# Box attention with its initial block merged in, later norms laced into its steps, V copied by ScalarE and its bias folded

## The chip, the cores and the metric

One NeuronCore of a Trainium2 chip runs the whole program in one launch. The metric is the device time of an execution in microseconds. Before the change it is 2660.81 us, the median of three runs (2659.33 to 2668.29). Everything is float32 except three small tables.

## The reference

The program is a stack of four layers, each an attention and a feed-forward part, over x of 32 sequences of 64 rows and 128 features (2048 rows). The change touches the first attention alone:

```
x = x + box_attention(layernorm(x), ctx, ctx, boxes)

emb = box_relational_embedding(boxes)      # sin/cos of 100*log of relative centres and sizes
g   = relu(einsum('bnmd,hd->bhnm', emb, Wg) + bg)          # 16 heads
q, k, v = xn @ Wq.T + bq, ctx @ Wk.T + bk, ctx @ Wv.T + bv # 16 heads of 64
a   = q k^T / sqrt(64)
mn  = softmax(log(clip(g, 1e-6)) + a)
out = (mn @ v) @ Wo.T + bo
```

As each row of mn sums to one, the bias of V adds bv @ Wo.T to every row of the output. The norm has no gain; the next layer begins with a norm of the sum.

## The kernel before, in words

The 2048 rows are 16 tiles of 128 rows (two sequences each), and 4 groups of 4 tiles. A norm (class `Norm`) is done for a group at once, in six parts on four engines: `centre` (VectorE: sum, subtraction), `square` (ScalarE), `variance` (VectorE), `root` (GpSimd: power -0.5), `scale` (VectorE), `turn` (TensorE: four transposes) and `keep` (ScalarE: copy into xnT).

The attention has two program blocks, one behind the other with a barrier between. The first, `box_start`, loads everything, does the norms of all four groups, and prepares the gate: `near_j` holds the box centres of all tiles on all partitions (matmuls of 4 rows, line 344, and ScalarE copies, line 297); GpSimd lays out `spread` (line 330); VectorE makes `waves_j` and `sizes` (lines 398 to 409). The gate's angles of a tile come from class `Nearness`: `compare` (VectorE, lines 210 to 214), `log` (ScalarE, line 219), `reduce` (VectorE, lines 229 to 235) and `sine` (ScalarE, line 241).

The second block runs `step(i)` for i from -1 to 16 on each engine; the order of the steps is written out by hand, and semaphores join the engines. In step i, the softmax of tile i, the projections and the gate of tile i+1, the output of tile i-1, and the angles of tiles i+2 and i+3 are worked on:

- TensorE: scores of i (line 692), values of i-1 (706), projection of k and q of i+1 (497), of v of i (544), output of i-1 (552), gate of i+1, first half (507, 509), turn of the probabilities of i (565), gate of i+1, second half. A norm's turn comes ahead of the gate.
- VectorE: maximum of i (580), subtraction (583), bias of k and of q of i+1 (575), product with the gate (599), sum (602), reciprocal (604), scaling (606), bias of v (610), x plus output of i-1 (615), norm, reduce of i+2, compare of i+3.
- ScalarE: copy of oT (713), exponential (652), a norm's square (131), relu of the gate of i+1, first half (641), copy of the turned probabilities (660), relu, second half, sine of i+2, logarithm of i+3. Sine, logarithm and exponential each load a table.
- GpSimd: a norm's power (145).

Step i = -1 adds bo to all of x (line 593). In this block the norms of the next layer are done too, for the groups that are finished (three of four).

## Time and profile before

The profile is of one execution, which took 2667.84 us by itself; its span, from the first to the last instruction, is 2666.0 us.

| | us |
|---|---|
| median of three runs | 2660.81 |
| the profiled execution, its span | 2667.84, 2666.0 |
| busy TensorE matmul, weight load | 2426.3 (91%), 1654.5 (62%) |
| busy VectorE, ScalarE, GpSimd | 1834.2 (69%), 1668.9 (63%), 1076.6 (40%) |
| first block of the box attention | 0 to 40.78 |
| its steps, to the last sum into x | 40.78 to 315.13 |
| the seven parts behind it | 315.13 to 2666.0 |

The engines are named PE (TensorE's matmuls), PEld (its weight loads), DVE (VectorE), ACT (ScalarE), POOL (GpSimd) and SP (the engine that issues loads). In a timeline row stand the start and the duration in us, the engine, the line of the kernel, the operation, output and inputs, how many instructions were merged into the row, and in brackets the idle time before it and what ended that. Busy shares are means over parts with different limits.

### The profile page before, as it was taken

Reading aid. Unit: us, or ns where it says so; the run is one execution under the profiler, and the core shown is the slowest. Engines: PE = TensorE matmul, PEld = TensorE weight load, DVE = VectorE, ACT = ScalarE, POOL = GpSimd, SP = SyncE. Lnnn points to the kernel's source line nnn. Section 1 sums busy time; section 2 is a strip of 40 time slices with the busy share of each in tenths; the row PEclk is TensorE's granted clock in tenths of the full one; section 3 lists DMA queues with packets and bytes.
Section 4 is the critical chain, followed back from the end, with each engine's and each line's share of the span. In section 5 each row is a group of like instructions: output and inputs, shape, how many; then the busy total and the mean of one; then the engine's idle time right before and its main releaser. Section 6 shows DMA issues by size and latency. Waiting matters only on the chain.

```text
span 2666.0 us, 60525 instructions
## 1 busy us (share of the span) xinstructions
PE 2426.3 (91%) x25552; PEld 1654.5 (62%) x25552; DVE 1834.2 (69%) x2644; ACT 1668.9 (63%) x2097; POOL 1076.6 (40%) x634
## 2 busy tenths in 40 slices
PE   5999899988778999689999999999999999999986
PEld 4999767766555556455665665665665665665653
DVE  6899512245775444678888888888888888888862
ACT  3666434333323112378888888888888888888873
POOL 1000000000000000277676667766767766767750
PEclk9999899998877999899999999999999999999998
DMA  4000110002000000000000001000100010000000
GB/s 141 2 2 2 45 29 1 1 1 74 1 1 1 1 0 1 17 2 2 2 11 26 10 2 35 10 2 2 35 10 2 2 35 10 1 2 2 2 6 12
DMA packets 36188, 36.02 MB, mean 14 GB/s; under 512 B 8500, under 2 KB 31692, under 8 KB 35020
## 3 DMA queue, kind: packets, MB, share of 16 engines
q1 hardware_dynamic: 35192, 32.04, 4.0%
q8 instruction: 204, 3.34, 0.5%
q14 instruction: 64, 0.52, 0.1%
q10 hardware_dynamic: 728, 0.11, 0.0%
HBM read 31.09 MB, written 1.05 MB: 12 GB/s over the span
## 4 chain that ended last, share of the span: by engine, by line
POOL 30%; issue 26%; PE 1%; POOLq 0%; ACT 0%; DVE 0%
POOL lt_rotated L1523 15%; POOL lt_scaled L1529 7%; POOL lt_p L1547 7%; POOL lt_xs L1539 1%; PE lt_psC L1444 1%; PE lt_psC L1452 0%; POOLq L1528 0%; PE lt_psC L1416 0%; ACT lt_gl L1598 0%; DVE lt_hT L1707 0%; POOLq L1522 0%; POOLq L1311 0%; PE lt_psD L1405 0%; PE lt_psC L1461 0%; DVE x_rows L1768 0%
## 5 line engine op out<-in xcount | busy, mean ns | idle before, releaser
L1529 POOL TENSOR_TENSOR lt_scaled<-lt_rotated,lt_norms 128x1024 f32<-128x1024 f32 x192 | 371.6, 1957 | 338.4 <-ACT lt_norms L1592 338.4
L1523 POOL TENSOR_TENSOR lt_rotated<-lt_straight,lt_crossed 128x1024 f32<-128x1024 f32 x192 | 451.3, 2372 | 25.9 <-DVE lt_crossed L1691 24.7
L145 POOL TENSOR_TENSOR ln_rstd<-ln_var,minus_half_sb 128x4 f32<-128x4 f32 x32 | 34.6, 1083 | 906.0 <-DVE ln_var L139 906.0
L1547 POOL TENSOR_TENSOR lt_p<-lt_p,lt_rsum 128x1024 f32<-128x1024 f32 x96 | 182.7, 1903 | 107.6 <-DVE lt_rsum L1748 107.6
L1697 DVE TENSOR_REDUCE lt_norm_sums<-lt_squares 128x32 f32<-128x2048 f32 x96 | 218.6, 2277 | 0.0
L2018 DVE SCALAR_TENSOR_TENSOR x_rows<-psY,route_weights,x_rows 128x128 f32<-128x128 f32 x256 | 72.1, 345 | 194.6 <-PE psY L1953 193.7
L1352 PE MATMUL lt_psA<-bank,lt_xs 128*128 128x512 f32 x384 | 194.3, 629 | 4.3 <-issue 2.2
L1988 ACT ACTIVATE hT<-psH,w_l_b 128x512 f32<-128x512 f32 x160 | 108.9, 688 | 141.2 <-PE psH L1945 138.0
L1369 PE MATMUL lt_psD<-bank,lt_xs 128*128 128x512 f32 x384 | 180.6, 593 | 2.4 <-DVE lt_p L1737 2.4
L1734 DVE TENSOR_REDUCE lt_rmax<-lt_psD 128x16 f32<-128x1024 f32 x96 | 117.6, 1225 | 93.2 <-PE lt_psD L692 93.2
L1352 PE MATMUL lt_psB<-bank,lt_xs 128*128 128x512 f32 x384 | 181.2, 594 | 0.4 <-issue 0.4
L1746 DVE TENSOR_REDUCE lt_rsum<-lt_p 128x16 f32<-128x1024 f32 x96 | 116.8, 1217 | 87.5 <-ACT lt_p L1633 87.5
L1416 PE MATMUL lt_psC<-lt_oT,bank 128*128 128x256 f32 x768 | 173.8, 379 | 0.9 <-ACT lt_gl L1598 0.9
L1444 PE MATMUL lt_psC<-lt_xn,lt_w 128*128 128x512 f32 (+1 forms) x288 | 145.2, 629 | 14.9 <-ACT lt_xn L1624 4.3
L1416 PEld LDWEIGHTS lt_psC<-lt_oT,bank 128*128 128x128 f32 x768 | 142.2, 190 | 19.0 <-issue 1.7
L1581 ACT COPY lt_oT<-lt_psC 128x1024 f32<-128x1024 f32 x96 | 96.4, 1004 | 90.1 <-PE lt_psC L706 90.1
L1574 ACT COPY lt_qT<-lt_psA 128x1024 f32<-128x1024 f32 x96 | 96.8, 1008 | 64.9 <-PE lt_psA L1398 63.8
L706 PE MATMUL lt_psC<-lt_pT,lt_v 64*64 64x64 f32 x6144 | 111.6, 220 | 23.4 <-ACT lt_rstd L1612 16.7
L1398 PEld LDWEIGHTS lt_psA<-ident_sb,lt_scaled 128*128 128x128 f32 x768 | 89.4, 141 | 69.6 <-issue 57.4
L1352 PEld LDWEIGHTS lt_psB<-bank,lt_xs 128*128 128x128 f32 x384 | 73.5, 192 | 94.0 <-issue 94.0
L1369 PEld LDWEIGHTS lt_psD<-bank,lt_xs 128*128 128x128 f32 x384 | 72.8, 190 | 93.5 <-issue 90.9
L1953 PEld LDWEIGHTS psY<-bank,hT 128*128 128x128 f32 x1024 | 121.5, 196 | 12.9 <-issue 12.9
(323 smaller groups left out, 5741.9 us busy)
## 6 DMA issues: line engine op xcount, KB each, us to landing
bank<-in_L_Wqkv SPq DMA_DIRECT2D x6, 1536.0 KB, 8.1
bank<-in_L_Wo SPq DMA_DIRECT2D x6, 512.0 KB, 9.7
bank<-in_L_ffn_w SPq DMA_DIRECT2D x1, 2048.0 KB
lt_w<-in_L_W SPq DMA_DIRECT2D x6, 341.0 KB
w_l_W<-in_L_ffn_W SPq DMA_DIRECT2D x3, 512.0 KB, 5.2
x_rows<-in_x SPq DMA_DIRECT2D x4, 256.0 KB, 4.0
ctxT_sb<-in_ctxT SPq DMA_DIRECT2D x1, 1024.0 KB, 5.8
w_l_w<-in_L_ffn_W SPq DMA_DIRECT2D x2, 512.0 KB
```

Source lines behind the costliest of these rows:

```text
L706: last = nc.tensor.matmul(ps[h2 * S:h2 * S + S, to:to + S], v[rows, at:at + S], pT[rows, of_p:of_p + S], start=True, stop=True)
L1352: last = nc.tensor.matmul(ps[:, c * GRP:(c + 1) * GRP], seen_by(n), wqkv[l % 2][:, at:at + GRP], start=True, stop=True)
L1369: last = nc.tensor.matmul(psD[:, c * GRP:(c + 1) * GRP], seen_by(n), wqkv[layer_of(n) % 2][:, at:at + GRP], start=True, stop=True)
L1416: last = nc.tensor.matmul(psC[:, GRP:GRP + 2 * P], wo[g // NG % 2][:, h, :], oT[pair % 2][:, h, :], start=(h == 0), stop=(h == HP - 1))
L1444: last = nc.tensor.matmul(psC[0:rows, which * GRP:(which + 1) * GRP], w1[l % 2][:, at:at + rows], xn[:], start=True, stop=True)
L1523: nc.gpsimd.tensor_tensor(rotated[:, which, :], straight[:, which, :], crossed[:, which, :], ALU.add).then_inc(sig("qk_rotated").sem, 1)
L1529: nc.gpsimd.tensor_tensor(v3(scaled[:, which, :], H), v3(rotated[:, which, :], H), cols(norms[:, which * H:(which + 1) * H]), ALU.mult).th ...
L1547: nc.gpsimd.tensor_tensor(v3(p[:], H), v3(p[:], H), cols(rsum[:]), ALU.mult).then_inc(sig("p_ready").sem, 1)
L1697: nc.vector.tensor_reduce(norm_sums[:, :, 0], squares[:].rearrange("p w (h e) -> p (w h) e", h=H), AX.X, ALU.add).then_inc(sig("norms_summ ...
L1734: nc.vector.tensor_reduce(rmax[:], v3(psD[:], H), AX.X, ALU.max).then_inc(sig("max_ready").sem, 1)
L1746: nc.vector.tensor_reduce(rsum[:], v3(p[:], H), AX.X, ALU.add).then_inc(sig("sum_ready").sem, 1)
L1953: last = nc.tensor.matmul(psY[:, e % 2, t * P:(t + 1) * P], hT[:, e % 2, m, t * P:(t + 1) * P], w2[:, e, m, :], start=(m == 0), stop=(m == ...
```

## The change

The two blocks become one. `box_start` is replaced by a class `Features`, whose parts each engine runs ahead of its steps. Of the norms before the attention only that of the first group is done there; those of groups 1 to 3 are centred in steps 0, 1 and 2, have their variance in the step behind and their turn in the one behind that. `norm_step` gives the six norms of the block their steps. A norm's variance moves from the end of VectorE's step to the place ahead of line 599.

V's bias leaves VectorE: v is copied from PSUM by ScalarE, between square and relu. TensorE multiplies bv with Wo in step 0 (`fold_bias`), VectorE copies the resulting row, TensorE spreads it over all partitions in step 1, and VectorE adds it to bo. The sum is added to x by VectorE for group 0 (step 2) and by GpSimd for the other groups, in place of the one addition at step -1. The loads are put in another order, with x of group 0 third, and the context in two parts. The spread matmuls are done two ahead of the first turn, and six between the first q projection and the first scores; the second compare comes last in VectorE's start.

```diff
+    def loads(self, sp):
+        load(sp, "ends", t["ends"][:], d["box_ends"])
+        load(sp, "rows", t["rows"][:], d["box_rows"])
+        load_x(0)
...
+        load(sp, "l0k", k.ctxT[:, 0:GRP], d["ctxT"][:, 0:GRP])
...
+    def on_scalar(self, act, psA, psC):
+        act.wait_ge(*sig("sizes_ready").got(1))
+        nc.scalar.activation(self.logs[:], self.logs[:], ACT.Ln).then_inc(sig("size_logs").sem, 1)
+        norm.square(act, 0)
+        spread(0)
+        spread(1)
+        geo.log(act, 0)
+        norm.keep(act, 0, 0, tiles_of(psC[:, GRP:2 * GRP]))
+        act.wait_ge(*sig("size_angles").got(1))
+        nc.scalar.activation(self.waves[:], self.angles[:], ACT.Sin).then_inc(sig("size_waves").sem, 1)
+        geo.sine(act, 0)
+        spread(2)
+        spread(3)
+        geo.log(act, 1)
+        for n in range(4, 8):
+            spread(n)
...
+    def on_gpsimd(self, pool):
+        pool.wait_ge(*sig("halves_set").got(1))
+        norm.root(pool, 0)
+        self.landed(pool, "near_weights", "eye2")
+        nc.gpsimd.tensor_tensor(t["spread"][:].rearrange("p c h i -> p (c h) i"),
...
+    def spread_sums(self, pe, n, ps):
+        c, at = n % 2, n // 2 * GRP
+        if n > 3:
+            pe.wait_ge(*sig("near_ready").got(n - 1))
...
+    def on_vector(self, dve, add_k_bias, add_q_bias):
...
+        norm.centre(dve, 0, 0)
...
+        norm.variance(dve, 0)
...
+        norm.scale(dve, 0)
+        dve.wait_ge(*sig("near_ready").got(2))
+        geo.compare(dve, 0)
...
+        geo.reduce(dve, 0)
+        self.landed(dve, "l0k", "l0q")
+        add_k_bias(0)
+        add_q_bias(0)
...
+        nc.vector.tensor_tensor(sizes[:], own[:], other[:], ALU.add).then_inc(sig("waves_laid").sem, 1)
+        geo.compare(dve, 1)
...
         def norm_step(i, after):
-            n = (i - after - TPG) // TPG
-            return n if (i - after) % TPG == 0 and 0 <= n < NG - 1 else None
+            starts = (None, 0, 1, 2, TPG, 2 * TPG, 3 * TPG)
+            return starts.index(i - after) if i - after in starts else None
...
             @block.scalar
                     if norm_step(i, 1) is not None:
                         norm.square(act, norm_step(i, 1))
+                    if is_unit(i):
+                        act.wait_ge(*sig("v_proj").got(i + 1))
+                        act.wait_ge(*sig("o_ready").got(i))
+                        nc.scalar.copy(v[:], psB[:]).then_inc(sig("v_ready").sem, 1)
                     if is_unit(i + 1):
                         relu(i + 1, 0)
...
             @block.tensor
+                def fold_bias():
+                    landed("l0o")
+                    pe.wait_ge(*sig("near_ready").got(8))
+                    for h in range(HP):
+                        last = nc.tensor.matmul(psC[0:1, 0:D], bv[:, h:h + 1], wo[:, h, :], start=(h == 0),
+                                                stop=(h == HP - 1))
+                    last.then_inc(sig("bias_folded").sem, 1)
...
+                first.spread_sums(pe, 0, psA)
+                first.spread_sums(pe, 1, psA)
+                first.landed(pe, "ident")
+                norm.turn(pe, 0, lambda i: psC[:, GRP + i * P:GRP + (i + 1) * P])
+                norm.kept(pe, 1)
+                pe.wait_ge(*sig("near_ready").got(2))
                 schedule(step)
...
             @block.vector
+                    if norm_step(i, 1) is not None:
+                        norm.variance(dve, norm_step(i, 1))
                     if is_unit(i):
                         dve.wait_ge(*sig("p_exp").got(i + 1))
...
-                    if is_unit(i):
-                        dve.wait_ge(*sig("v_proj").got(i + 1))
-                        dve.wait_ge(*sig("o_ready").got(i))
-                        nc.vector.tensor_tensor(v[:], psB[:], bv[:], ALU.add).then_inc(sig("v_ready").sem, 1)
+                    if i == 0:
+                        dve.wait_ge(*sig("bias_folded").got(1))
+                        nc.vector.tensor_copy(bv_row[:], psC[0:1, 0:D]).then_inc(sig("row_ready").sem, 1)
...
-                    if norm_step(i, 1) is not None:
-                        norm.variance(dve, norm_step(i, 1))
+                    if i == 2:
+                        dve.wait_ge(*sig("bias_totalled").got(1))
+                        dve.wait_ge(*sig("x_added").got(2))
+                        nc.vector.tensor_tensor(x[:, 0:TPG, :], x[:, 0:TPG, :], bo[:].unsqueeze(1).to_broadcast(
+                            [P, TPG, D]), ALU.add).then_inc(sig("rows_biased").sem, 1)
...
             @block.gpsimd
+                first.on_gpsimd(pool)
+                for n in range(1, 2 * NG - 1):
                     norm.root(pool, n)
+                    if n < NG:
+                        pool.wait_ge(*sig("bias_totalled").got(1))
+                        pool.wait_ge(*sig("ln_centred").got(n + 1))
+                        rows = x[:, n * TPG:(n + 1) * TPG, :]
+                        nc.gpsimd.tensor_tensor(rows, rows, bo[:].unsqueeze(1).to_broadcast([P, TPG, D]),
+                                                ALU.add).then_inc(sig("bias_added").sem, 1)
```

## Rows read from the trace of the kernel before

**Rows 1.** Busy time by engine in stretches; columns in the first line.
```profile
core 0: us, PE busy (x) PEld busy (x) DVE busy (x) ACT busy (x) POOL busy (x), PEclk, DMA share, GB/s
...
65.63:304.94 239.31, 232.77 (x3497) 213.07 (x3497) 208.68 (x313) 143.95 (x235) 3.16 (x3) 0.99 0.01 2
...
65.63:68.40 2.77, 2.77 (x13) 2.77 (x14) 2.67 (x6) 0.77 (x1) 0.00 (x0) 0.50 0.00 0
```

**Rows 2.** Timeline of TensorE's weight loads, turn of the probabilities, line 565.
```profile
65.63 1.57 PEld L565 LDWEIGHTS l_psD<-ident_sb,l_p 128*128 128x128 f32 x8 [3.30 <-DVE l_p L606]
...
114.38 0.86 PEld L565 LDWEIGHTS l_psD<-ident_sb,l_p 128*128 128x128 f32 x8 [0.22 <-DVE l_p L606]
130.18 0.86 PEld L565 LDWEIGHTS l_psD<-ident_sb,l_p 128*128 128x128 f32 x8 [0.22 <-DVE l_p L606]
146.99 0.91 PEld L565 LDWEIGHTS l_psD<-ident_sb,l_p 128*128 128x128 f32 x8
163.18 0.91 PEld L565 LDWEIGHTS l_psD<-ident_sb,l_p 128*128 128x128 f32 x8
```

**Rows 3.** Timeline of VectorE in an ordinary step.
```profile
110.31 1.23 DVE L599 SCALAR_TENSOR_TENSOR l_p<-l_g,l_p 128x1024 f32<-128x1024 f32 x1 [0.87 <-ACT l_p L652]
...
114.25 1.22 DVE L610 TENSOR_TENSOR l_v<-l_psB,l_bv 128x1024 f32<-128x1024 f32 x1
```

**Rows 4.** Timeline of ScalarE in the same step.
```profile
102.40 1.15 ACT L641 ACTIVATE l_g<-l_psA,l_bg 128x128 f32<-128x128 f32 x4 [1.67 <-PE l_psA L509]
...
109.22 1.06 ACT L652 ACTIVATE l_p<-l_p 128x1024 f32<-128x1024 f32 x1
114.39 1.14 ACT L641 ACTIVATE l_g<-l_psA,l_bg 128x128 f32<-128x128 f32 x4 [4.12 <-PE l_psA L509]
```

**Rows 5.** Timeline of TensorE and VectorE, spread matmuls, first projections and scores.
```profile
3.89 14.02 PE L344 MATMUL bf_ps<-bf_rows,bf_pick 4*128 4x512 f32 x16 [3.89 <-DMA bf_rows<-in_box_rows]
...
40.81 3.75 PE L497 MATMUL l_psB<-ctxT_sb,l_wk 128*128 128x128 f32 x16 [1.08 <-PEq L259]
...
46.47 1.23 DVE L575 TENSOR_TENSOR l_qT<-l_psA,l_bq 128x1024 f32<-128x1024 f32 x1 [0.44 <-PE l_psA L497]
...
47.76 1.05 PEld L692 LDWEIGHTS l_psD<-l_kT,l_qT 64*64 64x64 f32 x64 [1.52 <-issue]
```

**Rows 6.** The four loads of x: issue to landing, in one tile's view.
```profile
DMA to landing us min/median/max: 3.2/4.0/4.8
```

**Rows 7.** Timeline of VectorE in the first block.
```profile
11.67 0.42 DVE L376 TENSOR_SCALAR bf_turns<-bf_logs,bf_size_phase 128x64 f32<-128x64 f32 x2
...
13.89 0.68 DVE L122 TENSOR_REDUCE ln_sum<-x_rows 128x4 f32<-128x512 f32 x1
...
15.22 0.35 DVE L229 TENSOR_SCALAR l_turns<-l_logs,phase_sb 128x256 f32<-128x256 f32 x1
...
17.83 0.42 DVE L210 TENSOR_TENSOR l_logs<-l_sum_i,l_near 128x256 f32<-128x256 f32 x1
...
19.54 0.69 DVE L122 TENSOR_REDUCE ln_sum<-x_rows 128x4 f32<-128x512 f32 x1
...
21.66 2.29 DVE L398 TENSOR_TENSOR l_waves_j<-bf_waves,bf_own_seq 128x2048 f32<-128x2048 f32 x1
```

**Rows 8.** Timeline of a step with a variance, ScalarE, VectorE and GpSimd.
```profile
141.77 0.61 ACT L131 ACTIVATE ln_sq<-ln_xc 128x512 f32<-128x512 f32 x1
141.90 1.23 DVE L599 SCALAR_TENSOR_TENSOR l_p<-l_g,l_p 128x1024 f32<-128x1024 f32 x1
...
147.17 0.68 DVE L136 TENSOR_REDUCE ln_var<-ln_sq 128x4 f32<-128x512 f32 x1
...
148.13 1.05 POOL L145 TENSOR_TENSOR ln_rstd<-ln_var,minus_half_sb 128x4 f32<-128x4 f32 x1 [110.30 <-DVE ln_var L139]
...
148.88 0.42 DVE L232 SCALAR_TENSOR_TENSOR l_angles<-l_turns,l_angles 128x256 f32<-128x256 f32 x1
```

**Rows 9.** One line's instructions: durations in ns (min, median, max), first and last start.
```profile
L210 DVE TENSOR_TENSOR l_logs<-l_sum_i,l_near x3: 425/426/1995, 8.4 to 52.4; 128x256 f32<-128x256 f32 x3
...
L330 POOL TENSOR_TENSOR l_spread<-bf_wg_near,eye_sb x1: 3617/3617/3617, 6.5 to 6.5; 128x2048 f32<-128x2048 f32 x1
```

## What the change does to the time: the prediction

> **What bounds the kernel now.** The page's table of engines comes first (TensorE busy 91%, VectorE 69%), but both are means over eight layers, and the change touches the first one alone. So the trace is cut by time: the initial block runs to 40.78 us, the steps of the box attention to 315.13, and the other 2350 us are the same program before and after. Inside the steps I take one landmark, the turn of the probabilities (TensorE, line 565), which comes once a step, and ask what set its time. The first is at 65.63, the last at 304.94 [rows 1]; ordinary ones are 15.80 apart, as 114.38 and 130.18 [rows 2].
>
> In that stretch TensorE is busy 232.77 of 239.31 us and VectorE 208.68 [rows 1], which looks like TensorE's bound. The rows of one step say otherwise. VectorE stands idle 0.87 us before line 599, waiting for ScalarE's exponential [rows 3]; TensorE stands idle 0.22 before the turn, waiting for VectorE's line 606 [rows 2]. Followed from turn to turn, the loop is: turn at 98.58 (114.38 less 15.80), the second half of the gate matmuls, then ScalarE's relu at 102.40, 3.8 later; ScalarE goes through sine, logarithm, the copy of oT and three table loads to the end of the exponential at 110.28 [rows 4], 7.9 later; VectorE does lines 599 to 606 from 110.31, 4.0 to 4.1 us, and TensorE turns again at 114.38. Sum 15.8. The bias of V on VectorE (1.22, at 114.25) stands behind line 606 [rows 3], so behind the turn's releaser: it is not in the loop. That is the first thing to see, since VectorE's share suggests the opposite.
>
> The layer-norm steps differ. Where a norm is centred at the end of a step, the next turn is 16.81 later (146.99 less 130.18), and the one after it 16.19 [rows 2]: VectorE is late there, with V's bias as part of it.
>
> **The start, term by term.** The initial block and its barrier go; the first scores, now at 47.76 [rows 5], wait for a new chain instead.
> - x of the first group is issued third on SP's queue, at about 1.6 us, and takes 3.2 to 4.8 to land [rows 6]: 4.8 with the lower, since the queue is empty so early.
> - Centring 1.33 (13.89 to 15.22) [rows 7], ScalarE's square 0.61, the variance's reduction 0.68 with a small operation behind it (0.96 from its start, 147.17, to GpSimd's power at 148.13), and the power 1.05 [rows 8]. From 4.8 that is 8.8, and with the gaps between engines 9.0.
> - Then GpSimd lays out the gate weights (line 330, 3.62 us). Line 210 on VectorE takes 0.43, but 2.00 in the one case where it meets that instruction [rows 9]: it got through when GpSimd was done. Now the scaling of the norm and the first comparison (some 0.6 by its 128x512, half of a 1.22, and 1.71, from 17.83 to 19.54 [rows 7]) meet it whole, whichever goes first: 9.0 + 3.6 + 0.6 + 1.7 = 14.9. Bounds of this lock: 0 and 3.6; I take 3.6, as its row shows a full wait.
> - The size angles take 2.2 (11.67 to 13.89): 17.1. The reduction 2.6 (15.22 to 17.83) [rows 7]: 19.7.
> - TensorE's K and Q projections can't begin before ScalarE has kept the first turned norm, which its order puts behind the logarithm of the comparison: two short ScalarE operations after 14.9, 15.9. The bias of q began 5.66 after the first K matmul (40.81 to 46.47) [rows 5]: 21.6, and ends 22.8.
> - On VectorE follow waves_j 2.29 [rows 7], three operations of 128x1024 (3.6, at the 1.22 of V's bias [rows 3]) and the second comparison 1.7: 30.3.
> - ScalarE's second logarithm and one copy, about 1.0: 31.4. Only then may the last two pairs of spread matmuls run, and TensorE's scores are queued behind them. Sixteen such took 14.02 [rows 5], so four take 3.5: 34.9.
>
> First scores 34.9 instead of 47.8: -12.9. Of that something is given back. Before, the scores came right behind two projections; now behind four matmuls of four rows, which ran at 0.88 apiece for 14 us on end, and 6 us of idle. After an idle of 3.30 the turn at 65.63 had granted clock 0.50 (1.2 of 2.4 GHz) for 2.77 us [rows 1, 2], a loss of half, 1.4. I take 1.5; bounds 0 and about 5 (all gate matmuls of the first step at half speed). The start gives **-11.4**. All loads that this needs (the context's first quarter, wk, wq) stand ahead on SP's queue and are issued by 6 us; with x's longest landing of 4.8 [rows 6] doubled they are there by 15.9.
>
> The fold of V's bias (16 narrow matmuls in step 0) lies where TensorE waits 3.30 for the first turn [rows 2]; at the price of an output projection, under 2 us, it costs nothing, at both bounds.
>
> **The steps.** *V.* Its copy on ScalarE is a 128x1024 copy from PSUM; ScalarE idles 4.12 between the exponential and the next relu [rows 4], and the copy's input is there when the exponential ends. Between the exponential's 1.06 for as many elements [rows 4] and the 1.22 that VectorE took [rows 3], it fits with 3 us to spare: 0 per ordinary step. On VectorE 1.1 less behind the loop is also 0, until something else fills it.
>
> *Centring steps* (4, 8, 12): without V the tail is as long as in an ordinary step plus 0.2, and the 1.01 excess (16.81 less 15.80) goes: 3 x -1.0.
>
> *Variance.* It moves ahead of line 599, into the loop. Line 599 used to start at 141.90, when the exponential ended. Now VectorE first waits for the square, which ScalarE does behind the exponential and ends at 142.38, then works 0.8 (0.68 and the small operation): 143.2, so the loop is 1.3 longer [rows 8]. Queued behind it are line 599, the sums, line 606 and so the turn, for which TensorE waits. This comes in steps 1, 2, 3, 5, 9 and 13: 6 x 1.31, with the wait's own few hundredths, = 7.9.
>
> *Turning steps:* 0.39 of excess before (16.19 less 15.80), three of them, the last cheaper, 1.0 in all; now about 0.2 each in steps 4, 6, 10 and 14, 0.9 in all (the 0.39 less the 0.22 that TensorE idles before the turn). In steps 2 and 3 it hides under the variance. VectorE's longer tails of steps 1 and 2 (centring, scaling, rows' bias: rmax some 7.0 after the turn) delay TensorE by about the 1.0 that the old centring step shows, less than 1.3: hidden too.
>
> *GpSimd's three bias additions.* 128x512, a quarter of line 330's size: 0.9 each. In steps 2 and 3 the addition follows GpSimd's power and meets line 606, which reads two tensors; if that waits as line 210 did [rows 9], 0.45 each: 0.9. Bounds 0 and 1.8.
>
> GpSimd's power itself now starts when line 599 does. In the trace of before it ran from 148.13 to 149.18 while VectorE's line 232 began, which reads two tensors, at its usual 0.42 [rows 8]; so 0 in the sum, and 1.05 a step the other bound. The Trainium skill ("SBUF — State Buffer", section "SBUF: two separate sides") says that a VectorE instruction with two SBUF inputs and a GpSimd instruction that reads SBUF exclude one another for a whole instruction, whoever starts second waiting. The 2.00 of line 210 agrees with it, the 0.42 of line 232 does not; by the page the power could hold line 599 up, which is rival 4.
>
> *The first interval* carries the 1.4 of the low clock before; with the fold in the gap the idle is about 1.5, and after an idle of 1.52 the scores at 47.76 took 1.05 for 64, no longer than elsewhere [rows 5]. So -1.4.
>
> New excess over 15.80: 7.9 + 0.9 + 0.9 = 9.7. Old: 1.4 + 3.0 + 1.0 = 5.4. The steps give **+4.3**. The end (after the last turn) has V long ready before and after: 0.
>
> **Sum.** -11.4 + 4.3 = -7.1. The profiled execution took 2667.84 (span 2666.0), so 2660.7 on its terms. The median of the runs is 2660.81, 7 us lower; as the change is confined to a stretch that other layers don't see, I take the difference from the median: **2653.7 us**. With the bounds of lock, clock and landing the forecast's own range is -13 to 0.
>
> **Rivals.**
> 1. *VectorE is the bound.* Then each of 15 intervals loses the 1.14 of V as well: -7.1 - 17 = -24, 2636.6. For it: VectorE's 208.68 busy of 239.31 [rows 1]. Against it: the 0.87 of idle in the same step, in front of line 599. Chance 0.07.
> 2. *The lock is cheaper than its row.* No wait on line 330 and none on the additions: -3.6 - 0.9 more, -11.6, 2649.2. For it: GpSimd's spans are rough. Chance 0.12.
> 3. *TensorE's clock falls in the variance steps.* Their 1.5 of idle lies between 1.52 (no fall) and 3.30 (a fall): five more at 1.4, so 0, 2661. Chance 0.08.
> 4. *The power holds line 599 up.* 1.05 in six steps, 6.3 more: -0.8, 2660. For it line 210, against it line 232. Chance 0.06.
> 5. *Slower: the copy of V enters ScalarE's loop.* Place: between exponential and relu in all 16 steps; price 16 x 1.06 = 17.0, so +10, 2670.7. It decides from where V's projection ends later than 1 us before that relu, so that the 4.12 of idle [rows 4] no longer covers it; a late bias of k, which the projection waits for, could do that. Against it: 3 us of cover. Chance 0.07.
>
> That the merge doesn't move the start (loads late) would leave +4.3; I see no row for it and count it in what is left out.
>
> **How the numbers follow.** The forecast has 0.60. What a measurement of this kernel can tell from no change is 0.3%, 8 us, and the forecast sits at 7.1, so its chance splits: 0.25 faster, 0.33 same, 0.02 slower. With rivals 1 and 2 faster, 3 and 4 same, 5 slower: faster 0.44, same 0.47, slower 0.09. The range takes in rivals 2 to 4 and leaves out 1 and 5: 2641 to 2664.
>
> **What would show it.** First scores near 35 us, first turn near 54; ordinary turns still 15.8 apart; turns 17.1 apart where a variance is taken, with VectorE's idle ahead of the variance and none ahead of line 599's successor; ScalarE idle before the relu down from 4.1 to about 3.1. Ordinary turns at 14.7 would mean rival 1, at 16.8 rival 5; line 599 longer than 1.23 beside the power, rival 4; granted clock 0.5 behind the variance steps, rival 3; a comparison that ends near 11 us instead of 15, rival 2. First scores after 42 us would break the sum of the start.

## The result

The changed kernel takes 2656.87 us (median of 12 runs, 2652.31 to 2664.52) where the kernel before, in the same comparison, takes 2662.62 (12 runs, 2658.62 to 2668.29). The ratio is 0.9978, with a 95% interval of 0.9969 to 0.9988: 5.75 us faster, 0.22%. By the interval it is 3 to 8 us. The prediction, 7.1 faster, lies inside it. Its 2653.7 us was counted from a median of three runs, 1.8 below the median of the twelve. The program behind the first attention, the same in all kernels here, took between 2341 and 2352 us in the profiled executions, so the cause is read from landmarks of the first attention, whose distances from turn to turn repeat to a few hundredths wherever two kernels do the same. They are starts of rows in the timeline of TensorE's weight loads, and the end of VectorE's last sum into x.

| us | before | after | difference | predicted |
|---|---|---|---|---|
| first scores | 47.76 | 35.37 | -12.39 | -12.9 |
| first turn of the probabilities | 65.63 | 55.95 | -9.68 | -11.4 |
| first turn to last turn | 239.31 | 243.64 | +4.33 | +4.3 |
| last turn to last sum into x | 10.19 | 9.61 | -0.58 | 0 |
| last sum into x | 315.13 | 309.20 | -5.93 | -7.1 |

The last landmark's -5.93 agrees with what the clock on the whole program shows, -5.75. It comes from one profile of each kernel. In the four kernels that share the changed kernel's start (see the experiments) first scores and first turn scatter by 1.2 and 1.6 us, and the profile of after is the latest of the four.

The page of the profile after, busy time and share of the span (2655.9 us; before 2666.0): VectorE falls from 1834.2 to 1818.4, ScalarE rises from 1668.9 to 1683.0.

```profile
span 2655.9 us, 60609 instructions
...
PE 2424.9 (91%) x25570; PEld 1654.5 (62%) x25570; DVE 1818.4 (68%) x2631; ACT 1683.0 (63%) x2113; POOL 1083.7 (41%) x637
```

Busy time by stretch after, first turn to last turn, and the 2.75 us behind the first turn (columns: stretch, length, each engine's busy time and instructions, granted clock, DMA). They answer to [rows 1]: VectorE has 6 us less to do than before and the stretch is 4.33 longer, and the granted clock behind the first turn is 1.00 where it was 0.50.

```profile
core 0: us, PE busy (x) PEld busy (x) DVE busy (x) ACT busy (x) POOL busy (x), PEclk, DMA share, GB/s
55.95:299.59 243.64, 234.27 (x3510) 214.82 (x3510) 202.62 (x316) 160.52 (x257) 15.27 (x9) 1.00 0.01 2
55.95:58.70 2.75, 2.75 (x25) 2.75 (x26) 2.61 (x8) 1.08 (x2) 0.00 (x0) 1.00 0.00 0
```

The turns of the probabilities after (TensorE's weight loads, line 609; they answer to [rows 2]): start, duration, and in brackets the idle time before and what ended it.

```profile
55.95 0.86 PEld L609 LDWEIGHTS l_psD<-ident_sb,l_p 128*128 128x128 f32 x8 [1.31 <-DVE l_p L661]
...
73.07 0.86 PEld L609 LDWEIGHTS l_psD<-ident_sb,l_p 128*128 128x128 f32 x8 [0.88 <-DVE l_p L661]
...
90.58 0.85 PEld L609 LDWEIGHTS l_psD<-ident_sb,l_p 128*128 128x128 f32 x8
...
108.10 0.86 PEld L609 LDWEIGHTS l_psD<-ident_sb,l_p 128*128 128x128 f32 x8
...
124.14 0.91 PEld L609 LDWEIGHTS l_psD<-ident_sb,l_p 128*128 128x128 f32 x8
...
141.30 0.86 PEld L609 LDWEIGHTS l_psD<-ident_sb,l_p 128*128 128x128 f32 x8 [1.44 <-DVE l_p L661]
```

The first interval, with a variance, is 17.12. The next two, with a variance and an addition of GpSimd, are 17.51 and 17.52. The fourth, with a norm's turn alone, is 16.04; the fifth, with a variance, 17.16. Further on the ordinary ones are 15.79 to 15.85, as before.

### The profile page after: what moved, and what is told of

The parts are those of the page before. It is cut to its first block, busy times and chain, and to the rows that moved or that the text cites. A ratio compares the mean times of both kernels' runs of the same rounds, so it can differ in the third digit from the quotient of the medians.

```text
span 2655.9 us, 60609 instructions
## 1 busy us (share of the span) xinstructions
PE 2424.9 (91%) x25570; PEld 1654.5 (62%) x25570; DVE 1818.4 (68%) x2631; ACT 1683.0 (63%) x2113; POOL 1083.7 (41%) x637
## 3 DMA queue, kind: packets, MB, share of 16 engines
q8 instruction: 204, 3.34, 0.5%
HBM read 30.57 MB, written 1.05 MB: 12 GB/s over the span
## 4 chain that ended last, share of the span: by engine, by line
POOL 31%; issue 26%; PE 1%; POOLq 0%; ACT 0%; DVE 0%
POOL lt_rotated L1560 16%; POOL lt_scaled L1566 7%; POOL lt_p L1584 7%; POOL lt_xs L1576 1%; PE lt_psC L1481 1%; PE lt_psC L1489 0%; POOLq L1565 0%; PE lt_psC L1453 0%; ACT lt_gl L1635 0%; DVE lt_hT L1744 0%; POOLq L1559 0%; POOLq L1348 0%; PE lt_psD L1442 0%; PE lt_psC L1498 0%; DVE x_rows L1805 0%
## 5 line engine op out<-in xcount | busy, mean ns | idle before, releaser
L1679 ACT COPY lt_v<-lt_psD 128x1024 f32<-128x1024 f32 x96 | 97.3, 1014 | 49.7 <-PE lt_psD L1406 49.7
```

## Where the time went in the trace of after

**The start.** VectorE's and GpSimd's timelines. The scaling of the first norm (line 151) takes 0.69 in later steps and 4.03 here, 9.35 to 13.38, beside line 334 from 9.22 to 12.84. So nearly the whole of GpSimd's instruction stands in the path, as [rows 9] had suggested by a part of it: the scaling is over 0.54 us after it. The first comparison ends at 14.96, the second at 30.68.

```profile
9.35 4.03 DVE L151 TENSOR_TENSOR ln_sq<-ln_xc,ln_rstd 128x512 f32<-128x512 f32 x1 [0.60 <-POOL ln_rstd L145]
...
14.67 0.29 DVE L214 TENSOR_SCALAR l_logs<-l_logs 128x256 f32<-128x256 f32 x1
...
22.15 1.23 DVE L626 TENSOR_TENSOR l_qT<-l_psA,l_bq 128x1024 f32<-128x1024 f32 x1 [0.97 <-PE l_psA L518]
...
30.39 0.29 DVE L214 TENSOR_SCALAR l_logs<-l_logs 128x256 f32<-128x256 f32 x1
```

```profile
8.22 1.03 POOL L145 TENSOR_TENSOR ln_rstd<-ln_var,minus_half_sb 128x4 f32<-128x4 f32 x1 [7.79 <-DVE ln_var L139]
9.22 3.62 POOL L334 TENSOR_TENSOR l_spread<-bf_wg_near,eye_sb 128x2048 f32<-128x2048 f32 x1
```

**The clock.** Busy time by stretch, from the last spread matmuls (31.6) over the scores (35.3) and the gate (37.2) to the first K projection of the steps (44.7). Column PEclk is the granted clock: half (1.2 of 2.4 GHz) up to 41.3 us. The 64 scores take 1.90 in the table, 1.05 before [rows 5].

```profile
31.60:35.30 3.70, 3.64 (x4) 1.16 (x4) 3.33 (x10) 1.08 (x3) 0.00 (x0) 0.50 0.02 8
35.30:37.20 1.90, 1.90 (x65) 1.80 (x64) 0.23 (x1) 0.59 (x1) 0.00 (x0) 0.50 0.03 9
37.20:41.30 4.10, 4.10 (x27) 4.02 (x20) 2.45 (x2) 0.00 (x0) 0.00 (x0) 0.50 0.00 0
41.30:44.70 3.40, 3.40 (x32) 3.40 (x32) 0.00 (x0) 1.14 (x4) 0.00 (x0) 0.99 0.00 0
```

From the first score to that projection, both by their weight loads (35.37 and 44.56), it is 9.19 us. Before, it was 6.47, from 47.76 [rows 5] to this row:

```profile
54.23 1.87 PEld L497 LDWEIGHTS l_psB<-ctxT_sb,l_wk 128*128 128x128 f32 x16
```

The difference is 2.72, where the prediction had 1.5. In the other three kernels with this start it is 2.28 to 2.51.

TensorE runs at half rate earlier in the start, too, and there the column doesn't show it: PEclk reads 1.00 up to 24.2 us, yet the projection of K takes 3.78 for 16 matmuls that take 1.95 at 44.67, and the 16 matmuls of 4 rows in [rows 5] took 0.88 each under a reading of 1.00. So ahead of its first fall the rate is read from the durations. TensorE's timeline of after, the projections of K and Q, and of before, the one of Q:

```profile
15.94 3.78 PE L518 MATMUL l_psB<-ctxT_sb,l_wk 128*128 128x128 f32 x16 [1.37 <-ACT xnT L167]
19.52 2.60 PE L518 MATMUL l_psA<-xnT,l_wq 128*128 128x128 f32 x16
```

```profile
44.36 2.07 PE L497 MATMUL l_psA<-xnT,l_wq 128*128 128x128 f32 x16
```

The four kernels with this start take 1.95 to 2.60 for the projection of Q, and in all four the first scores come 13.25 us behind its end. So their scatter, 1.2 us, comes from ahead of that: 0.3 from the landing of x, the rest from when TensorE's rate rises in these two projections.

**A step with a variance.** VectorE, and GpSimd beside it, in step 3. VectorE waits 0.37 for the square, and line 654 starts at 103.62, directly behind the variance. GpSimd's power starts at 103.78 and takes 1.94 instead of the 1.05 of [rows 8], while line 654 keeps its 1.23: GpSimd waited for VectorE, not the other way round. The addition behind it (line 710, 105.70 to 106.97) is met by line 661, which takes 1.63 instead of 1.23. That is the 0.40 by which this interval exceeds 17.12.

```profile
102.81 0.69 DVE L136 TENSOR_REDUCE ln_var<-ln_sq 128x4 f32<-128x512 f32 x1 [0.37 <-ACT ln_sq L131]
...
103.62 1.23 DVE L654 SCALAR_TENSOR_TENSOR l_p<-l_g,l_p 128x1024 f32<-128x1024 f32 x1
...
106.42 1.63 DVE L661 TENSOR_TENSOR l_p<-l_p,l_rsum 128x1024 f32<-128x1024 f32 x1
```

```profile
103.78 1.94 POOL L145 TENSOR_TENSOR ln_rstd<-ln_var,minus_half_sb 128x4 f32<-128x4 f32 x1 [14.34 <-DVE ln_var L139]
105.70 1.27 POOL L710 TENSOR_TENSOR x_rows<-x_rows,l_bo 128x512 f32<-128x512 f32 x1
```

The power beside line 232 in [rows 8] had disagreed with the Trainium skill ("SBUF — State Buffer", section "SBUF: two separate sides"), by which whoever of the two starts second waits. Here both cases agree with it: the power, 0.16 behind line 654, waits 0.9, and line 661, behind the addition, waits 0.40. The trace of before had a case of the same kind: the power that begins at 21.90, 0.24 behind line 398 [rows 7], takes 2.94 instead of 1.01. Line 232 stays an exception: in nine meetings, three before and six in the experiment late_variance, it kept 0.42 or 0.43 beside a power that had begun some 0.7 earlier and wasn't over. No run here shows why.

**An ordinary step.** ScalarE after (answers to [rows 4]): V's copy, 0.99, follows the exponential at once, and 3.33 us of idle remain before the relu, of 4.12.

```profile
183.81 1.06 ACT L486 ACTIVATE l_p<-l_p 128x1024 f32<-128x1024 f32 x1
184.78 0.99 ACT L492 COPY l_v<-l_psB 128x1024 f32<-128x1024 f32 x1
189.10 1.14 ACT L475 ACTIVATE l_g<-l_psA,l_bg 128x128 f32<-128x128 f32 x4 [3.33 <-PE l_psA L532]
```

VectorE in the same step (answers to [rows 3]): 0.76 of idle stays ahead of line 654, so it isn't the bound here either.

```profile
184.90 1.23 DVE L654 SCALAR_TENSOR_TENSOR l_p<-l_g,l_p 128x1024 f32<-128x1024 f32 x1 [0.76 <-ACT l_p L486]
```

## The experiments

All ten start from the changed kernel. The landmarks, in us:

| kernel | first scores | first turn | first to last turn | last sum into x | median | ratio to before, 95% |
|---|---|---|---|---|---|---|
| changed | 35.37 | 55.95 | 243.64 | 309.20 | 2656.87 | 0.9969 to 0.9988 |
| late_variance | 34.94 | 55.31 | 239.60 | 304.15 | 2655.32 | 0.9958 to 0.9980 |
| early_square | 34.21 | 54.35 | 237.79 | 302.59 | 2646.63 | 0.9923 to 0.9952 |
| v_on_vector | 34.34 | 54.51 | 247.43 | 312.16 | 2660.15 | 0.9980 to 1.0001 |
| early_compare | 29.64 | 49.29 | 243.60 | 303.24 | 2646.99 | 0.9919 to 0.9952 |
| late_spread | 32.21 | 52.28 | 243.69 | 305.98 | 2654.99 | 0.9958 to 0.9982 |
| busy_gap1 | 34.66 | 54.99 | 243.64 | 308.30 | 2655.43 | 0.9961 to 0.9985 |
| busy_gap2 | 33.37 | 52.77 | 243.66 | 306.47 | 2653.72, one run | |
| combo | 26.50 | 45.83 | 237.84 | 293.22 | 2641.94 | 0.9913 to 0.9940 |
| wide | 35.24 | 54.05 | 243.68 | 307.92 | 2657.68, one run | |
| combo_wide | 25.40 | 44.39 | 237.77 | 291.57 | 2641.24, one run | |

Where the start is unchanged (the first four kernels), the first scores lie between 34.21 and 35.37 and the first turn between 54.35 and 55.95, so what an edit of the start gains is known to 1 or 2 us only. Against the changed kernel's, the medians move by up to 4 us more or less than the last landmark. The distance from turn to turn is the steadiest view.

**1. The variance back at the end of VectorE's step (late_variance).** Is it the variance in the loop that lengthens the steps?

```diff
                         add_q_bias(i + 1)
-                    if norm_step(i, 1) is not None:
-                        norm.variance(dve, norm_step(i, 1))
...
                         norm.centre(dve, n % NG, n)
+                    if norm_step(i, 1) is not None:
+                        norm.variance(dve, norm_step(i, 1))
                     if is_unit(i + 2):
```

> The changed kernel with the variance back at the end of VectorE's step, all else as changed. Loop theory (turn, gate, ScalarE, lines of the product, turn; the variance costs 1.3 only because it stands in front of the product): the intervals between turns that hold a variance and nothing else on VectorE (steps 5, 9, 13) fall from 17.1 to 15.8-15.9, step 1 too; in steps 2 and 3 VectorE's tail grows to some 7.9 us and the interval goes to about 18.2 instead of 17.5. First to last turn 243.6 -> about 240.5. First turn unchanged at 55.95. Rival (VectorE's total work sets the steps, the place of the variance is free): 243 to 244.

Measured: 239.60 us. The variance intervals behind step 3 are 15.85, 15.79 and 15.79 instead of 17.16, 17.12 and 17.11. The first is 16.15. Those of steps 2 and 3 are 18.20 and 17.61, longer than the changed kernel's, as the tail of VectorE's step is longer there. The theory holds in steps 5, 9 and 13: the 1.3 is the place of the variance, not its work.

**2. The square a step earlier (early_square).** The variance stays ahead of line 654; ScalarE squares in the step that centres, behind the copy of pT, so VectorE needn't wait for it behind the exponential.

```diff
-                    if norm_step(i, 1) is not None:
-                        norm.square(act, norm_step(i, 1))
                     if is_unit(i):
                         act.wait_ge(*sig("v_proj").got(i + 1))
...
+                    if norm_step(i, 0) is not None:
+                        norm.square(act, norm_step(i, 0))
                     if is_unit(i + 1):
                         relu(i + 1, 1)
```

> The changed kernel with ScalarE's square moved into the step of the centring, ahead of the second relu, where ScalarE idles 1.7 us; the variance stays ahead of the product. Loop theory: VectorE then does the variance (0.8) inside the 0.87 us in which it waits for the exponential, so intervals of steps 5, 9 and 13 fall from 17.1 to 15.8-15.9, step 1 likewise, steps 2 and 3 to about 17.4 (late VectorE); first to last turn 243.6 -> 238 to 239, total about -5. Rival (the variance costs its own 0.8 of VectorE's time wherever it stands): intervals 16.6, first to last turn about 241.5.

Measured: 237.79 us, intervals of 15.84, 15.79 and 15.79 in steps 5, 9 and 13. VectorE's timeline in such a step: the variance starts as soon as q's bias is done and is over when the exponential is, so line 654 starts without a wait behind it and with no delay.

```profile
193.90 1.23 DVE L626 TENSOR_TENSOR l_qT<-l_psA,l_bq 128x1024 f32<-128x1024 f32 x1 [0.28 <-PE l_psA L518]
195.04 0.68 DVE L136 TENSOR_REDUCE ln_var<-ln_sq 128x4 f32<-128x512 f32 x1
195.75 0.17 DVE L139 TENSOR_SCALAR ln_var<-ln_var 128x4 f32<-128x4 f32 x1
195.88 1.23 DVE L654 SCALAR_TENSOR_TENSOR l_p<-l_g,l_p 128x1024 f32<-128x1024 f32 x1
```

So the price of a variance in the loop was the wait for the square: in VectorE's 0.76 to 0.87 of idle the variance itself fits. The intervals of steps 1 to 3 stay longer, 16.16, 17.01 and 17.04. In step 2 VectorE, late from its longer tail, runs through without a wait, and line 661 still meets GpSimd's addition (1.62 instead of 1.23), as it does in step 3. With this edit the steps are 1.5 us shorter than before the change.

**3. V's copy on VectorE again (v_on_vector).** VectorE copies v ahead of the sum into x; ScalarE does not.

```diff
-                        act.wait_ge(*sig("v_proj").got(i + 1))
-                        act.wait_ge(*sig("o_ready").got(i))
-                        nc.scalar.copy(v[:], psB[:]).then_inc(sig("v_ready").sem, 1)
...
+                    if is_unit(i):
+                        dve.wait_ge(*sig("v_proj").got(i + 1))
+                        dve.wait_ge(*sig("o_ready").got(i))
+                        nc.vector.tensor_copy(v[:], psB[:]).then_inc(sig("v_ready").sem, 1)
```

> The changed kernel with V copied by VectorE at the place where its bias was added before, not by ScalarE. Loop theory: V's copy stands behind the turn's releaser, so ordinary intervals (7, 8, 11, 12) stay at 15.8; steps 2 and 3, whose VectorE tail is already 7 us, go to about 18; first to last turn 243.6 -> 244.5 to 246. Rival (VectorE is the bound): every interval 1.1 longer, 243.6 -> 260.

Measured: 247.43 us; ordinary intervals 15.79 to 15.85, so VectorE isn't the bound. The sum was over by 1.4 us, in one place: the second interval is 20.02. VectorE's longer tail lets the bias of k end late there; TensorE's projection of v waits 1.95 us for it and then takes 3.50 instead of 1.88. Its timeline row, and the granted clock, 0.50 from 84 to 86 us:

```profile
83.51 3.50 PE L582 MATMUL l_psB<-l_wv,ctxT_sb 128*128 128x512 f32 x4 [1.95 <-DVE l_kT L622]
```

```profile
82.00:84.00 2.00, 0.49 (x1) 0.30 (x2) 2.00 (x3) 1.99 (x3) 0.00 (x0) 0.96 0.00 0
84.00:86.00 2.00, 2.00 (x4) 0.71 (x3) 1.97 (x4) 0.04 (x1) 0.54 (x1) 0.50 0.00 0
```

A late bias of k thus cost twice here, by the wait and by the clock that fell behind it. With V on ScalarE it isn't late. The move of V gains 247.43 - 243.64 = 3.8 us, 2.5 of them in that one interval and the rest in the intervals of steps 1, 3, 4, 6 and 10. None of it lies in those of steps 5, 9 and 13, which follow a centring and hold a variance: they are 17.17, 17.11 and 17.11 with V on VectorE, as without, and in step 5 VectorE still waits 1.17 us for the square.

**4. The second comparison earlier (early_compare).** It moves from the end of VectorE's start to directly behind the first reduction.

```diff
         geo.reduce(dve, 0)
+        geo.compare(dve, 1)
         self.landed(dve, "l0k", "l0q")
...
         nc.vector.tensor_tensor(sizes[:], own[:], other[:], ALU.add).then_inc(sig("waves_laid").sem, 1)
-        geo.compare(dve, 1)
```

> The changed kernel with the second comparison of the start moved from the end of VectorE's start to ahead of the bias of k. Theory of the start (the scores are queued behind the last spread matmuls, which wait for ScalarE's logarithm of that comparison): first scores 35.4 -> about 30.4, first turn 55.95 -> about 51, the rest shifted, total -5; the low clock of the first scores and gates remains. Rival (the first scores or gates wait for VectorE's total work, sizes and reductions, whatever their order): first turn 55 to 56.

Measured: first scores 29.64, first turn 49.29, 6.66 earlier than in the changed kernel and 5.1 to 6.7 earlier than in the four kernels with its start; some 5 were expected. The chain of the changed kernel's start is as the prediction had it: scores behind the last spread matmuls, these behind ScalarE's copies, these behind the logarithm of a comparison that VectorE did last. With this edit the logarithm no longer waits for the comparison, which ends at 21.27: it starts at 25.43, behind two copies of spread matmuls and a table load on ScalarE.

**5. GpSimd's gate weights later (late_spread).**

```diff
         self.landed(pool, "near_weights", "eye2")
+        pool.wait_ge(*sig("geo_step").got(self.geo.COMPARE + self.geo.REDUCE))
```

> One edit to the changed kernel: GpSimd lays out the gate weights (line 334, 3.62 us) only when the first reduction is done, near 16 us, instead of at 9.22 beside the scaling of the first norm (line 151, 4.03 us where a later one takes 0.69). Theory (VectorE stands still for the whole of line 334): line 151 goes back to about 0.7, the first comparison ends near 11.5 instead of 14.96, and all that follows moves up by 3.3 to 3.5: first scores near 32.0 (35.37), first turn near 52.5 (55.95), if the bias of k, which then runs beside line 334 and reads PSUM, isn't held up as well; steps as before, 243.6; time -3.4, so about 2653.5. Rival (a load sets the pace behind the comparison: the context or the weights of k and q): the projections stay at 15.9 and first scores at 35 to 35.4; time unchanged. Second rival (the biases of k and q wait for line 334 like line 151 did): they end only near 19.8 and 21 or later, first scores at 33.5 to 35.

Measured: first scores 32.21, first turn 52.28, 3.67 earlier than in the changed kernel and 2.1 to 3.7 earlier than in the four with its start. VectorE's timeline: line 151 at its usual 0.69, so the first comparison ends at 11.71 instead of 14.96; the biases of k and q (line 627, one input from PSUM) keep their 1.23 and 1.22 beside GpSimd's line 335 (16.65 to 20.27); line 398, which reads two SBUF tensors, takes 2.85 instead of 2.28, so it waited for GpSimd's end.

```profile
9.44 0.69 DVE L151 TENSOR_TENSOR ln_sq<-ln_xc,ln_rstd 128x512 f32<-128x512 f32 x1 [0.60 <-POOL ln_rstd L145]
...
16.70 1.23 DVE L627 TENSOR_TENSOR l_kT<-l_psB,l_bk 128x1024 f32<-128x1024 f32 x1 [0.22 <-DVE l_angles L235]
18.43 1.22 DVE L627 TENSOR_TENSOR l_qT<-l_psA,l_bq 128x1024 f32<-128x1024 f32 x1 [0.50 <-PE l_psA L519]
19.57 2.85 DVE L398 TENSOR_TENSOR l_waves_j<-bf_waves,bf_own_seq 128x2048 f32<-128x2048 f32 x1
```

```profile
16.65 3.62 POOL L335 TENSOR_TENSOR l_spread<-bf_wg_near,eye_sb 128x2048 f32<-128x2048 f32 x1 [7.32 <-DVE l_angles L235]
```

The lock had cost line 151 its 3.34 (4.03 less 0.69), and beside work that reads PSUM all but 0.57 of it goes away. Neither a load nor the biases took its place.

**6 and 7. Work for TensorE ahead of the last spread matmuls (busy_gap1, busy_gap2).** One projection of k more, or two, whose result nobody reads.

```diff
                         for n in range(2, 8):
+                            if n == 6:
+                                for again in range(1):
+                                    project(psD, wk, ctxT, 0)
                             first.spread_sums(pe, n, psC)
```

> One edit to the changed kernel: TensorE does one projection of k more (16 matmuls of 128 rows, its result is written over unused and read by nobody) in the 4.4 us of idle ahead of the last two pairs of spread matmuls. The granted clock is 0.50 from 24.2 to 41.3 us in the changed kernel. Theory (the idle and the 4-row matmuls together hold the clock down, 128-row matmuls raise it): the scores and the gate matmuls run at full clock, 64 scores in about 1.05 us instead of 1.99 and from the first score to the first k projection 6.5 us instead of 9.30; with spread matmuls also nearer 0.43 than 0.85, first turn between 51 and 53.5 instead of 55.95. Rival (the four 4-row matmuls right ahead of the scores lower the clock by themselves): 9.3 stays between 8.5 and 9.3, first turn 55 to 56.

> As the kernel with one more projection of k, but with two (32 matmuls of 128 rows, unused), which end later than the wait they fill: by 0 to 3 us. Theory: the clock is full when the scores begin, whatever the one projection did, and from first score to first k projection are 6.5 us; first scores between 34 and 37, first turn 52 to 55. Rival (4-row matmuls lower the clock by themselves): 8.5 to 9.3 between them, first turn 56 to 59.

Measured with one: from first score (34.66) to the first K projection (43.60 by its weight load) 8.94 us; the last spread matmuls and the scores still run at half clock (0.85 a matmul, 1.99). The clock fell while the extra projection ran, though it is made of 128-row matmuls: the granted clock is 1.00 to 26 us and 0.62 from 26 to 28. The theory missed and the rival's 8.5 to 9.3 held: kernels with the unchanged start have 8.75 to 9.19, and the 0.96 by which the first turn is earlier lies within their scatter. Measured with two: the last spread matmuls run at full clock (4 in 1.98 us), and the scores begin so, but the clock falls while they run (1.41 for 64), and from first score to projection it is 8.01 us, neither the 6.5 of the theory nor the rival's 8.5. First turn 52.77, 1.6 to 3.2 earlier than in the kernels with the unchanged start. TensorE's timeline, first of busy_gap1, then of busy_gap2:

```profile
25.04 2.51 PE L518 MATMUL l_psD<-ctxT_sb,l_wk 128*128 128x128 f32 x16
30.95 3.78 PE L345 MATMUL l_psC<-bf_rows,bf_pick 4*128 4x512 f32 x4 [3.40 <-ACT l_near L308]
34.66 1.99 PE L732 MATMUL l_psD<-l_kT,l_qT 64*64 64x64 f32 x64
```

```profile
25.54 3.84 PE L518 MATMUL l_psD<-ctxT_sb,l_wk 128*128 128x128 f32 x32
31.46 1.98 PE L345 MATMUL l_psC<-bf_rows,bf_pick 4*128 4x512 f32 x4 [2.08 <-ACT l_near L308]
33.37 1.41 PE L732 MATMUL l_psD<-l_kT,l_qT 64*64 64x64 f32 x64
```

Idle and 4-row matmuls were still mixed: in both kernels TensorE does 3.8 us of 4-row matmuls ahead of the extra work and idles behind it. Runs 9 and 10 separate the two.

**8. Three edits together (combo).** Edits 2 and 4, and edit 5 with the wait set behind the second comparison, `2 * self.geo.COMPARE + self.geo.REDUCE`.

> Three edits to the changed kernel together: a norm's square at the end of ScalarE's step before (by itself steps 237.8 instead of 243.6), the second comparison right behind the first reduction (by itself first turn -6.7), and GpSimd's line 334 only after that comparison, near 18 us (by itself -3.4 expected). If they add: first scores near 26.5, first turn near 46, steps 237.8, last sum into x near 294 instead of 309.2, time about 2642, ratio to the kernel before 0.992. Rival (line 334, now beside the biases or the waves, holds VectorE up there instead): first turn 47.5 to 49.5, time 2643 to 2646. Rival (loads or the first turn's own chain end the gain): first turn near 49, time 2645 to 2647.

Measured: first scores 26.50, first turn 45.83, steps 237.84, last sum 293.22, 16.0 earlier than after. The first account holds. The part of the rival that came about costs nothing at the end: line 399, the waves, takes 3.63 instead of 2.28 beside GpSimd, and the sizes are ready at 27.58, ahead of the gate at 28.42. 2641.94 us is 0.9927 of the kernel before (0.9913 to 0.9940): this interval lies below the changed kernel's (0.9969 to 0.9988), so this version is the faster of the two.

**9 and 10. 128 rows in place of 4 (wide, combo_wide).** The six pairs behind the q projection, in the changed kernel and in the kernel of the three edits; the gate of tiles 4 to 15 then comes from other numbers.

```diff
-        k.nc.tensor.matmul(ps[:, c * GRP:(c + 1) * GRP], t["pick"][:, c, :], t["rows"][:, at:at + GRP],
+        lhs, rhs = (t["pick"][:, c, :], t["rows"][:, at:at + GRP]) if n < 2 else (k.ident[:], t["wk"][:, c * GRP:(c + 1) * GRP])
+        k.nc.tensor.matmul(ps[:, c * GRP:(c + 1) * GRP], lhs, rhs,
```

> The changed kernel, but the six pairs of spread matmuls behind the q projection (all 12 matmul records of 4 rows there) multiply 128 rows instead of 4, with columns of wk in place of the box centres; so the gate of tiles 4 to 15 is computed from other numbers. Idle of TensorE ahead of the last pairs stays, about 4 to 6 us. Theory (the idle lowers the clock, whatever the rows of the matmuls): granted clock 0.50 in the last pairs and in the scores, 0.85 a matmul and 1.99 for the 64 scores, from first score to first k projection 9.0 to 9.3; first turn 54.5 to 56. Rival (the 4 rows lower it): clock 1.00 up to the idle at least, the last pairs at 0.43, the scores at 1.05 and 6.5 us from first score to k projection; first turn 51 to 52.

> The kernel with the three edits, with the same six pairs of 128 rows instead of 4 (the gate of tiles 4 to 15 from other numbers). Here TensorE idles only 1.1 to 3 us ahead of the last pairs. Rival (the 4 rows lower the clock): clock 1.00 throughout, last pairs 1.8 us instead of 3.6, scores 1.05, gate 5.4; the gate then waits for the sizes on VectorE, which end at 27.6, so first turn 44.0 to 44.6 instead of 45.83. Theory (any idle of this length lowers it): clock 0.50 as before, first turn 45.5 to 46. A full clock here and a low one in the changed kernel with the same matmuls would say that the length of the idle decides.

Measured: they part. Busy time by stretch of wide: the first eight matmul records end at 25.5 at full clock; the clock stays at 1.00 into the 6.0 us of idle and is at half when the last pairs run (31.53). The scores take 1.99. But the clock is full again at 37.5 us, not at 41.3 as in the changed kernel, and from first score to K projection (35.24 to 42.66) it is 7.42, which neither the theory's 9.0 to 9.3 nor the rival's 6.5 had; the first turn, 54.05, is ahead of the theory's 54.5.

```profile
24.00:26.00 2.00, 1.50 (x4) 0.30 (x2) 2.00 (x2) 1.61 (x2) 0.00 (x0) 1.00 1.01 378
...
30.00:32.00 2.00, 0.47 (x1) 0.47 (x2) 1.36 (x5) 1.38 (x3) 0.00 (x0) 0.67 0.43 156
32.00:34.00 2.00, 2.00 (x3) 0.70 (x3) 1.77 (x5) 0.36 (x1) 0.00 (x0) 0.50 0.01 4
```

In combo_wide, with 1.08 us of idle at the same place, the clock never falls: its timeline has the last four matmul records in 1.98 and the scores in 1.16, and the gate waits for the sizes, as expected (first turn 44.39, within 44.0 to 44.6). In combo, with 4 rows and the same 1.08, the last pairs run at half clock. First combo_wide, then combo:

```profile
23.49 1.98 PE L347 MATMUL l_psC<-l_wk,ident_sb 128*128 128x512 f32 x4 [1.08 <-ACT l_near L308]
25.40 1.16 PE L731 MATMUL l_psD<-l_kT,l_qT 64*64 64x64 f32 x64
```

```profile
22.90 3.67 PE L346 MATMUL l_psC<-bf_rows,bf_pick 4*128 4x512 f32 x4 [1.08 <-ACT l_near L308]
26.50 1.98 PE L730 MATMUL l_psD<-l_kT,l_qT 64*64 64x64 f32 x64
```

Both causes exist, each shown by one profile. Matmuls of 4 rows lowered the clock where 128 rows at the same place and with the same idle kept it; and a long idle lowered it with 128 rows too. The changed kernel has both: its clock fell to 0.50 near 24.2 us, while the 4-row matmuls ran, and was still there 4.44 us of idle later. Of its loss of 2.72 behind the first score, 0.95 (7.42 less 6.47) is left in wide, so the larger part goes with the 4 rows. What the idle would cost by itself in the changed kernel isn't shown: combo, with 1.08 of it, has 7.94.

## Why the prediction was right or wrong

- **What bounds a step.** Right. Ordinary intervals stayed at 15.79 to 15.85 with 1.2 us less on VectorE, and also with V's copy given back to it (experiment 3). Rival 1 falls.
- **V's copy at 0.** Right: 0.99 to 1.01 in an idle of which 3.33 is left in an ordinary step. Rival 5 falls.
- **Centring steps, 3 x -1.0.** The sum comes out, but V's move has no part in it here: with V back on VectorE the three intervals are as long (experiment 3), as the wait for the square covers VectorE's longer tail. The prediction had counted such a cover in steps 2 and 3 and not in these. Where the variance is out of the loop (experiment 1), with V on ScalarE, they are 15.79 to 15.85.
- **Variance, 6 x 1.31 = 7.9.** Right in size: excesses over 15.80 of 1.32, 1.32, 1.32 (steps 2 and 3 less their 0.40), 1.37, 1.31, 1.31, in sum 7.95. Experiments 1 and 2 show the cause in steps 5, 9 and 13, the wait for the square; its own work is covered. In steps 2 and 3 VectorE's longer tail lies under it, as was said.
- **Turning steps 0.9:** 0.24 four times, 0.95. **GpSimd's additions, 2 x 0.45:** 2 x 0.40. The working of the additions was off and came out near by luck: they take 1.27 instead of 0.9 each, and by the rows of step 3 an addition that began 0.9 earlier, with the power not held up, would have ended ahead of line 661 (106.07 against 106.42).
- **The power.** Costed at 0 for line 654, which is right, but on the ground that neither holds the other up. One does: the power waits. Rival 4 had it the wrong way round, and the power at 21.90 in the trace of before could have told.
- **The lock on line 334, 3.6.** Right: lock and scaling were put at 4.2 together and took 4.03, and in experiment 5 the comparison ends 3.25 earlier. Rival 2 falls.
- **First scores at 34.9:** 35.37. Comparison 14.96 (14.9) and K projection 15.94 (15.9) are as worked out. The bias of q began 6.21 behind the K projection instead of 5.66, as TensorE's projection of Q took 2.60 instead of 2.07, and the last pairs took 3.71 instead of 3.5. The miss of 0.5 is smaller than the scatter of this landmark (34.21 to 35.37).
- **The fold of V's bias, 0.** Right: it takes 1.9 us of TensorE in step 0, and line 654 there still waits for the exponential.
- **The low clock, 1.5.** The term that was mis-sized: 2.72. The step took the loss from a single idle of 3.30 [rows 2], with 2.77 us at half clock [rows 1]. Here half clock holds from the last pairs through the scores to 41.3 us, as TensorE comes from 4-row matmuls, idle, and 4-row matmuls again; experiments 9 and 10 show both to lower it, the 4 rows more here. The 2.72 lies inside the bounds that the prediction gave, 0 and about 5. The first turn kept full clock, as said, and so did the turns in the variance steps: 0.86 at 73.07 and 141.30. Rival 3 falls.
- **The end, 0:** 9.61 instead of 10.19. In the ten experiments, none of which is aimed at it, it lies between 9.2 and 10.5, so this needn't be a part of the change; why it varies wasn't tried.

In sum the start gave 1.7 less than predicted (0.5 before the scores, 1.2 at the clock), and the end 0.6 more. That the whole came within 1.2 of the forecast is helped by the end, to which nothing was done, and the +4.3 of the steps holds a term, the additions, that came near by luck.

## What to carry to other kernels

A step that waits for two engines is priced by its wait, not by its work: the variance cost 1.31 a step because its square stood behind the exponential; with the square one step ahead both are free in steps 5, 9 and 13. When a block is merged to let work begin earlier, follow each engine's queue past the new start: one comparison that stood last on VectorE cost 5 to 7 us, and one GpSimd instruction beside VectorE cost 3.3. Terms that fall into the same step needn't add: the wait for the square hid the tail that V's move had shortened. And look at what TensorE does right ahead of the work that now begins sooner: here matmuls of 4 rows and an idle there left 5.9 us of what follows at half clock.

## What the runs showed of the hardware

- Half clock behind 4-row matmuls: the same place with 128 rows ran at full clock (last pairs 1.98 instead of 3.67 us, combo_wide and combo).
- The profile's granted clock reads 1.00 at the start of the program although matmuls run at half rate there (16 of K's projection in 3.78 us, later in 1.95).
- The clock can fall while full-size work runs: in busy_gap1 it fell during 128-row matmuls that followed 3.8 us of 4-row ones.
- GpSimd beside VectorE: an operation with two SBUF inputs waited until GpSimd's instruction was done (4.03 for 0.69; 3.63 for 2.28), one that reads PSUM not at all (1.23 beside 3.62 of GpSimd), and GpSimd waited likewise where VectorE began first (1.94 for 1.05). A power of 128x4 that had begun some 0.7 us earlier didn't hold an operation of 128x256 up (0.42, nine times).
